# Attention output normalised by group, a centred wo, and x1 turned in 4-byte elements

## The chip, the cores and the metric

The kernel runs on one core of a Trainium2 chip. The metric is the device time of one launch in microseconds. Engines are named as in the profile: PE (TensorE; PEld are its weight loads), DVE (VectorE), ACT (ScalarE), POOL (GpSimd) and SP (SyncE, which here only issues transfers).

## The reference, cut to what matters

Four batches of 1024 tokens of width 256 pass one block: attention of 16 query heads over 4 key and value heads with rotary positions and a causal mask, and then a gated feed-forward net with ternary weights, each with a layernorm before it, a layernorm behind it and a residual.

```python
x = x + layernorm(attention(layernorm(x)))          # o @ Wo + bo, softmax scaled by 1/16
x = x + layernorm(ffn(layernorm(x)))                # w3(sigmoid(w1 x) * (w2 x)), w in {-1, 0, 1}
def layernorm(x, eps=1e-5):
    return (x - mean(x)) / sqrt(var(x) + eps)
```

## The kernel before

The four batches run one after the other; the first three in a loop in which each also does the front part of the next, the last one without it. A batch has 8 token tiles of 128 and 2 halves of 512 tokens, and the 16 heads are 4 groups of 4. The order of the work is a table of steps, computed ahead by `batch_steps` (L99 to L178) and followed by each engine in program order (`run`): an engine does those steps that it has a part in. `spread` lays extra steps between the steps of a group by their cost on PE, and `staged` makes a software pipeline of the output stage.

- Group g (`group_steps`, L81): 12 quads of 4 scores (L522), each followed by an exp on ACT (L721) into `probs`, and behind them 12 `values` (L545) that gather the weighted values of the four heads and their sums, transposed, in a PSUM bank; after each half ACT copies it to `oT` (L731). Between the scores of groups 0 to 2 stand the 36 row maxima of the next group (PE L501 and L504, DVE L874), then the split of the maxima in three parts on DVE (L883 to L891), and `turn_queries_max`, in which PE turns the queries with them (L455, in the bank `psX`) and ACT copies them to `qtb` (L710). In groups 1 and 2 the statistics and the normalisation of the next batch's x lie on DVE beside them (L819, L833).
- Group 3 first has the products with Wqkv of the next batch (L438, L449), then `turn_keys`, and behind that the output stage of tiles 0 to 3 and the first 14 maxima of the next batch's group 0.
- The output stage, by tile (`OUT_STAGES`, L108): `turn_out` turns the tile of `oT` for all 16 heads (PE L562, into bank 2 of `psA`), DVE takes the reciprocal of the sums (L897) and multiplies (`normal`, L904), `turn_back` turns the result (PE L575, `psX`) and ACT copies it (L737), `times_wo` is the product with Wo (PE L583, `psX`), DVE adds the bias (`y`, L911), takes statistics (L915, L920), POOL makes the power -0.5 of the variance (L1033, L1035), DVE normalises (z, L925) and adds x (L933), takes statistics of x1 (L937, L942), POOL again, DVE normalises and scales (xs, L948), ACT makes the upper half in 2-byte elements (L744), POOL the lower (L1082), PE turns both (`turn_x1`, L596) and ACT copies both to `xT` (L749).
- The middle: the same stage for tiles 4 to 7 beside the up products of the first 512 tokens (`up_gate` and `up_other`, PE L611; `gate`, a sigmoid on ACT L756 and a product on DVE L955; `parts`, ACT L766 and POOL L1089). `MID_PRODUCTS` says how many of these products stand in each stage.
- The tail: the up products of the second half, the `down` products (L634), their layernorm and the store, and the rest of the next batch's maxima.

Each engine waits in its own program order, so that a wait on PE holds everything that is behind it in the table. `psX` is a single bank that turned queries, `turn_back`, `times_wo` and the even `down` products use in turn; who writes it next waits for the reader of the use before.

```python
            def times_wo(b, t):
                pe.wait_ge(onT_ready, b * NT + before("turn_back", "times_wo", t))
                if t > 0:
                    pe.wait_ge(y_ready, b * NT + t)
```

## Time and profile before

| | us |
|---|---|
| three runs | 902.31, 902.3, 902.61 |
| median | 902.31 |
| the profiled execution | 902.52 |
| its span in the profile | 900.7 |
| busy: PE, DVE, ACT, POOL | 758.1, 648.5, 501.8, 277.4 |
| copy of oT of half 0 of group 0, batches 0 to 3, at | 83.94, 297.76, 511.6, 722.09 |

The span is the time between the first and the last instruction; the rest of an execution's time lies around it. Busy time is a union: two matmuls that overlap count once, and the ends of matmuls are modelled. The copies of `oT` in the last line mark one place of each batch; from one to the next it is 213.8, 213.8 and 210.5 us. The idle time of an engine is put down to what released it, and the chain of waits follows the work that ended last back through these releases.

### The profile page before, as it was taken

How to read it: one execution, taken by the hardware profiler on the slowest of the kernel's cores; microseconds unless marked ns; L12 is line 12 of the kernel's file. 1: busy time of each engine (PE TensorE's matmuls, PEld its weight loads, DVE VectorE, ACT ScalarE, POOL GpSimd, SP SyncE). 2: the span in 40 equal slices, each digit the busy share in tenths (PEclk: the TensorE clock that was granted, in tenths of full speed). 3: DMA queues.
4: the chain of work that ended last, by engine and by line, in shares of the span. 5: the costliest groups of instructions: out<-in, count | busy, mean ns of one | idle time of the engine just before them, and what ended most of it. 6: DMA issues, size and time to landing. Idle time of an engine off the chain costs nothing.

```text
span 900.7 us, 16953 instructions
## 1 busy us (share of the span) xinstructions
PE 758.1 (84%) x4742; PEld 346.6 (38%) x4742; DVE 648.5 (72%) x1357; ACT 501.8 (56%) x1086; POOL 277.4 (31%) x473
## 2 busy tenths in 40 slices
PE   3669999987796999997877899998779799987875
PEld 2323333443443333353435333344335333333433
DVE  4996789665785788768587778966578678736554
ACT  4417777664333787674352677766443477776341
POOL 2001221213555112114266222121355511124366
PEclk9798999998999999999899999999899999999979
DMA  6130000010003000000000300001000200000001
GB/s 192 35 106 1 2 1 1 2 36 13 1 7 116 22 1 2 1 13 24 13 1 31 114 2 1 1 2 36 13 1 13 82 1 1 2 0 1 1 1 48
DMA packets 19713, 21.24 MB, mean 24 GB/s; under 512 B 2720, under 2 KB 17312, under 8 KB 19616
## 3 DMA queue, kind: packets, MB, share of 16 engines
q1 hardware_dynamic: 19616, 20.06, 7.4%
q8 instruction: 47, 0.77, 0.4%
q14 instruction: 50, 0.41, 0.2%
HBM read 11.67 MB, written 4.19 MB: 18 GB/s over the span
## 4 chain that ended last, share of the span: by engine, by line
PE 55%; DVE 15%; issue 13%; ACT 9%; POOL 6%; DMA 1%; SPq 1%; DVEq 0%; ACTq 0%; POOLq 0%
PE psF L545 15%; PE psA L501 10%; PE psF L522 9%; PE psF L611 7%; DVE pmax L874 6%; ACT probs L721 6%; PE psA L449 4%; PE psX L583 3%; POOL rt L1035 2%; PE psA L504 2%; PE psA L562 2%; POOL outb L1100 1%; DVE z L970 1%; ACT qtb L710 1%; PE psX L455 1%
## 5 line engine op out<-in xcount | busy, mean ns | idle before, releaser
L874 DVE TENSOR_REDUCE pmax<-psA 128x4 f32<-128x512 f32 x576 | 361.1, 682 | 91.4 <-PE psA L504 49.0
L721 ACT ACTIVATE probs<-psF 128x512 f32<-128x512 f32 (+3 forms) x768 | 323.0, 499 | 143.7 <-PE psF L522 142.0
L522 PE MATMUL psF<-qtb,kpad 128*128 128x512 bf16 (+3 forms) x768 | 229.5, 332 | 21.6 <-ACT probs L721 7.4
L501 PE MATMUL psA<-kpad,qta 128*128 128x512 bf16 x576 | 221.6, 392 | 23.6 <-DVE pmax L874 18.1
L1066 POOL TENSOR_SCALAR_AFFINE_SELECT probs<-probs 128x512 f32<-128x512 f32 x128 | 85.9, 671 | 366.8 <-ACT probs L721 366.8
L522 PEld LDWEIGHTS psF<-qtb,kpad 128*128 128x128 bf16 x768 | 73.3, 98 | 123.0 <-ACT probs L721 64.8
L545 PE MATMUL psF<-probs,vones 128*32 128x512 f32 (+3 forms) x1152 | 110.3, 493 | 1.8 <-POOL probs L1066 1.2
L501 PEld LDWEIGHTS psA<-kpad,qta 128*128 128x128 bf16 x576 | 55.1, 98 | 144.5 <-DVE pmax L874 102.4
L1033 POOL TENSOR_SCALAR ve<-mv 128x1 f32<-128x1 f32 (+1 forms) x104 | 21.8, 210 | 175.4 <-DVE mv L920 126.4
L1089 POOL TENSOR_TENSOR probs<-gt,probs 128x512 f16<-128x512 f32 x48 | 55.4, 1155 | 28.1 <-ACT probs L766 28.1
L1035 POOL TENSOR_TENSOR rt<-ve,neghalf 128x1 f32<-128x1 f32 (+1 forms) x104 | 61.0, 587 | 8.7
L611 PE MATMUL psF<-xT,w2T 128*128 128x512 f16 x192 | 50.6, 387 | 6.1 <-DVE gt L955 6.1
L611 PE MATMUL psF<-xT,w1T 128*128 128x512 f16 x192 | 52.7, 400 | 1.6 <-ACT xT L749 1.4
L504 PE MATMUL psA<-maskb,identb 128*128 128x512 bf16 x128 | 50.7, 396 | 0.0
L756 ACT ACTIVATE sg<-psF 128x512 f32<-128x512 f32 x48 | 28.6, 595 | 39.0 <-PE psF L611 39.0
L449 PE MATMUL psA<-wqkv,xnT 128*128 128x384 f32 x128 | 49.1, 508 | 0.3 <-ACT xnT L692 0.3
L545 PEld LDWEIGHTS psF<-probs,vones 128*32 128x32 f32 x1152 | 29.0, 109 | 51.5 <-issue 30.9
L955 DVE SCALAR_TENSOR_TENSOR gt<-psF,sg 128x512 f32<-128x512 f32 x48 | 33.0, 687 | 20.0 <-PE psF L611 8.6
L897 DVE RECIPROCAL rsum<-psA 128x16 f32<-128x16 f32 x32 | 8.1, 254 | 49.7 <-PE psA L562 49.7
L545 PE MATMUL psF<-probs,vlast 128*32 128x512 f32 (+3 forms) x384 | 41.8, 558 | 0.0
L744 ACT ACTIVATE xhl<-xs 128x256 f16<-128x256 f32 x32 | 13.3, 417 | 41.2 <-DVE xs L948 41.2
L840 DVE TENSOR_TENSOR qk<-psA,bqkv 128x320 f32<-128x320 f32 x32 | 15.7, 492 | 28.0 <-PE psA L449 26.8
(99 smaller groups left out, 863.4 us busy)
## 6 DMA issues: line engine op xcount, KB each, us to landing
x_pre<-in_L_attn_x SPq DMA_DIRECT2D x8, 512.0 KB, 4.4
kpad<-ktall SPq DMA_DIRECT2D x64, 64.0 KB, 2.0
x_res<-in_L_attn_x SPq DMA_DIRECT2D x4, 1024.0 KB, 8.0
out<-outb SPq DMA_DIRECT2D x32, 128.0 KB, 1.7
probs<-in_L_ffn_w SPq DMA_DIRECT2D x2, 640.0 KB, 7.8
probs<-in_L_ffn_w SPq DMA_DIRECT2D x1, 704.0 KB, 8.9
wqkv<-in_L_attn_Wq SPq DMA_DIRECT2D x1, 256.0 KB, 4.7
wo<-in_L_attn_Wo SPq DMA_DIRECT2D x1, 256.0 KB, 8.2
```

The lines of the kernel that those rows point to most:

```text
L449: mm = nc.tensor.matmul(psA[:, 1 + t % 2, 0:NQKV], xnT[:, t % 2, k * P:(k + 1) * P], wqkv[:, k, :], start=(k == 0), stop=(k == KT - 1))
L501: mm = nc.tensor.matmul(psA[:, bank, :], qta[:, g % 2, qi * P:(qi + 1) * P], kpad[:, g, :, j * P:(j + 1) * P], start=True, stop=(j < qi))
L504: mm = nc.tensor.matmul(psA[:, bank, :].rearrange("p (h k) -> p h k", h=GH), identb[:], maskb[:].rearrange("p (a k) -> p a k", a=1).to_bro ...
L522: nc.tensor.matmul(psF[:, U % S_BANKS, 0:CH - skip], kpad[:, g, h, j * P:(j + 1) * P], qtb[:, g % 2, c * CH + skip:(c + 1) * CH], start=Tr ...
L545: mm = nc.tensor.matmul(psF[HR * h:HR * h + HR, S_BANKS, skip:CH], v, probs[:, Q % RING, h, 0:CH - skip], start=(j == 0), stop=(j == CB * ...
L611: mm = nc.tensor.matmul(psF[:, bank + k % 2, :], w[:, kt, ht * P:(ht + 1) * P], xT[:, part * KT + kt, cc * CH:(cc + 1) * CH], start=(n == ...
L721: nc.scalar.activation(probs[:, Q % RING, h, 0:n], psF[:, U % S_BANKS, 0:n], ACT.Exp).then_inc(exp_done, 1)
L874: nc.vector.tensor_reduce(pmax[:, qi, :, j], psA[:, max_bank(g, u, banks)[0], :].rearrange("p (h k) -> p h k", h=GH), AX.X, ALU.max).then_ ...
L955: nc.vector.scalar_tensor_tensor(out=gt[:, k % 2, :], in0=psF[:, 2 + k % 2, :], scalar=HS / XS, in1=sg[:, k % 2, :], op0=ALU.mult, op1=ALU ...
L1035: nc.gpsimd.tensor_tensor(rt[:, cols], ve[:, cols], neghalf[:, cols], ALU.pow).then_inc(rstd_done, 1)
L1066: nc.gpsimd.affine_select(out=v, in_=v, compare_op=ALU.is_ge, fill=0.0, base=0, pattern=[[0, GH], [1, P]], channel_multiplier=-1).then_inc ...
L1089: nc.gpsimd.tensor_tensor(hT[:, cc, 1, ht, :], gt[:, k % 2, :], hT[:, cc, 0, ht, :], ALU.subtract).then_inc(lo_ready, 1)
```

## The change

The output stage is cut differently, in four points.

- *By group.* `turn_out` turns one half (512 tokens) of one group as soon as it is in `oT`, which becomes a ring of four; DVE normalises it at once into `on`, which now holds all tokens. `BESIDE` puts these steps among the scores: of group g's half 0 behind quad 9 of g, of half 1 behind quad 1 of g + 1. `turn_back` turns the columns of two groups for a half, the first two in group 2, the others in group 3 and in the middle (`turned_back`). All of them go through `psX`, and `x_read` makes each use wait for the reader of the one before. The copies behind `turn_back` take 512 elements each, 4 in a batch.
- *wo without its mean.* At the start ACT takes from each row of wo, and from the bias, its mean over the columns (`centre`), so y has mean zero without more ado. The bias is a third product in `times_wo`, over one row. ACT squares y with a running sum (`y_square`), copies it, and POOL makes the power of the sum; DVE's addition of the bias, its statistics and z fall away, and `add_x` is one fused instruction.
- *x1 turned in 4-byte elements.* PE turns xs as it is (two blocks for four), ACT copies the turned tile to the upper half of `xT` in 2-byte elements, and DVE subtracts that from the turned tile (`lower`). POOL has no part in it any more.
- *The table.* `OUT_STAGES` has 8 steps for 13 with a longest lag of 3 for 6, and each of the 10 stages of the middle has one product.

The diff, cut to its core:

```diff
-MID_PRODUCTS = (1, 1, 0, 0, 2, 2, 1, 1, 1, 1)
+MID_PRODUCTS = (1, 1, 1, 1, 1, 1, 1, 1, 1, 1)
...
+BESIDE = {(g, 9): [("turn_out", g, 0)] for g in range(NG - 1)}
+BESIDE |= {(g, 10): [("normal", g, 0)] for g in range(NG - 1)}
+BESIDE |= {(g + 1, 1): [("turn_out", g, 1)] for g in range(NG - 1)}
+BESIDE |= {(g + 1, 2): [("normal", g, 1)] for g in range(NG - 1)}
+BESIDE |= {(2, 4): [("turn_back", 0, 0)], (2, 6): [("turn_back", 0, 1)]}
...
+        steps += [(0, x) for x in BESIDE.get((g, qd), [])]
...
-OUT_STAGES = [("turn_out", 0), ("split_x", 5), ("residual", 3), ("turn_x1", 6), ("times_wo", 2),
-              ("y_spread", 2), ("add_x", 3), ("y_mean", 2), ("normal", 0), ("scaled", 4), ("turn_back", 1),
-              ("x1_spread", 3), ("x1_mean", 3)]
+OUT_STAGES = [("turn_x1", 3), ("times_wo", 0), ("add_x", 1), ("y_square", 0), ("scaled", 2),
+              ("x1_spread", 1), ("lower", 3), ("x1_mean", 1)]
+def turned_back(b_pair, c):
+    return [[("turn_out", NG - 1, c)], [("normal", NG - 1, c)], [("turn_back", b_pair, c)]]
...
-    i = max(order.index(x) for x in (("score", NG - 1, NQ - 1, GH - 1), ("turn_x1", CB - 1))) + 1
+    i = max(order.index(x) for x in (("score", NG - 1, NQ - 1, GH - 1), ("lower", CB - 1))) + 1
...
-    for stage, n, m in zip(staged(range(CB, NT), OUT_STAGES), MID_PRODUCTS, MID_MAXIMA):
+    for stage, n, m in zip(turned_back(1, 1) + staged(range(CB, NT), OUT_STAGES), MID_PRODUCTS, MID_MAXIMA):
...
-                  [("turn_weights", n) for n in range(2 * KT)] + [("quantise", 2)]
+                  [("turn_weights", n) for n in range(2 * KT)] + [("centre", k) for k in range(KT + 1)] + [("quantise", 2)]
...
-        oT = sb("oT", [P, NG, T])
-        on = sb("on", [P, 2, D])
-        onT = sb("onT", [P, 2, KT * P])
-        rsum = sb("rsum", [P, NH])
+        oT = sb("oT", [P, O_RING, CH])
+        o_both = sb("o_both", [P, 2, KT * T])
+        on = o_both[:, 0, :].rearrange("p (t d) -> p t d", d=D)
+        onT = o_both[:, 1, :].rearrange("p (k n) -> p k n", k=KT)
+        rsum = sb("rsum", [P, CB * GH])
...
+        def x1_turned(t):
+            return psA[:, A_BANKS - 1, 0:D]
...
+            def x_read(b, *step):
+                name, *args = x_before(*step) or ("down",)
+                if name == "turn_queries":
+                    pe.wait_ge(qta_ready, b * NG + (args[0] + 1))
+                elif name == "turn_queries_max":
+                    pe.wait_ge(qtb_ready, b * NG + (args[0] + 1))
+                elif name == "turn_out":
+                    pe.wait_ge(on_ready, FROM + b * NG * NC + (args[0] * NC + args[1] + 1))
+                elif name == "turn_back":
+                    pe.wait_ge(onT_ready, b * KT * NC + (args[0] * NC + args[1] + 1))
+                elif name == "times_wo":
+                    pe.wait_ge(y_ready, b * NT + (args[0] + 1))
+                else:
+                    pe.wait_ge(z2_ready, FROM + b * NT)
...
+            def turn_out(b, g, c):
+                pe.wait_ge(oT_ready, b * NG * NC + (g * NC + c + 1))
+                x_read(b, "turn_out", g, c)
+                for n in range(CB):
+                    mm = nc.tensor.transpose(psX[:, n * P:(n + 1) * P],
+                                             oT[:, (g * NC + c) % O_RING, n * P:(n + 1) * P], ident[:])
+                mm.then_inc(ot_mm, 1)
+            def turn_back(b, k, c):
+                pe.wait_ge(on_ready, FROM + b * NG * NC + ((NG // KT * (k + 1) - 1) * NC + c + 1))
+                x_read(b, "turn_back", k, c)
+                for n in range(CB):
+                    mm = nc.tensor.transpose(psX[:, n * P:(n + 1) * P], on[:, c * CB + n, k * P:(k + 1) * P], ident[:])
+                mm.then_inc(ont_mm, 1)
+            def times_wo(b, t):
+                pe.wait_ge(onT_ready, b * KT * NC + ((KT - 1) * NC + t // CB + 1))
+                x_read(b, "times_wo", t)
+                nc.tensor.matmul(psX[:, 0:D], ones[0:1, 0:P], bo_row[:], start=True, stop=False)
+                for k in range(KT):
+                    mm = nc.tensor.matmul(psX[:, 0:D], onT[:, k, t * P:(t + 1) * P],
+                                          wo[:, k, :], start=False, stop=(k == KT - 1))
+                mm.then_inc(wo_mm, 1)
+            def turn_x1(b, t, nxt):
+                pe.wait_ge(xs_ready, b * NT + (t + 1))
...
-                for part in range(2):
-                    for k in range(KT):
-                        i = part * KT + k
-                        mm = nc.tensor.transpose(psA[:, 2, :].bitcast(F16)[:, i * P:(i + 1) * P],
-                                                 xhl[:, t % 2, part, k * P:(k + 1) * P], identh[:])
+                for k in range(KT):
+                    mm = nc.tensor.transpose(x1_turned(t)[:, k * P:(k + 1) * P],
+                                             xs[:, t % 2, k * P:(k + 1) * P], ident[:])
                 mm.then_inc(x2T_mm, 1)
...
-            pe.wait_ge(weights, 16 * 2)
+            pe.wait_ge(centred, KT + 1)
...
+                act.wait_ge(ot_mm, FROM + b * NG * NC + max(0, C - O_RING + 1))
+                nc.scalar.activation(oT[:, C % O_RING, :], psF[:, S_BANKS, :], copy).then_inc(oT_ready, 1)
+            def turn_back(b, k, c):
+                act.wait_ge(ont_mm, FROM + b * KT * NC + (k * NC + c + 1))
+                act.wait_ge(wo_mm, FROM + b * NT)
+                nc.scalar.activation(onT[:, k, c * CH:(c + 1) * CH], psX[:, :], copy,
                                      scale=float(D) ** -0.5).then_inc(onT_ready, 1)
-            def split_x(b, t):
-                act.wait_ge(xs_ready, b * NT + (t + 1))
-                act.wait_ge(x2T_mm, FROM + b * NT + max(0, t - 1))
-                nc.scalar.activation(xhl[:, t % 2, 0, :], xs[:, t % 2, :], copy).then_inc(xh_ready, 1)
+            def y_square(b, t):
+                act.wait_ge(wo_mm, FROM + b * NT + (t + 1))
+                act.wait_ge(y_squared, b * NT + t)
+                nc.scalar.activation(ysq[:], psX[:, 0:D], ACT.Square, scale=float(D) ** -0.5,
+                                     accum_out=yss[:, t:t + 1]).then_inc(y_squared, 1)
+                act.wait_ge(x1_ready, FROM + b * NT + max(0, t - 1))
+                nc.scalar.activation(y[:, t % 2, :], psX[:, 0:D], copy).then_inc(y_ready, 1)
             def turn_x1(b, t):
                 act.wait_ge(x2T_mm, FROM + b * NT + (t + 1))
                 act.wait_ge(up_mm, FROM + b * NK)
-                nc.scalar.activation(xT[:, :, t * P:(t + 1) * P],
-                                     psA[:, 2, :].bitcast(F16)[:, 0:2 * KT * P].rearrange("p (i n) -> p i n", n=P),
-                                     copy).then_inc(x2T_ready, 1)
+                nc.scalar.activation(xT[:, 0:KT, t * P:(t + 1) * P],
+                                     x1_turned(t).rearrange("p (i n) -> p i n", n=P), copy).then_inc(xh_ready, 1)
...
+            def centre(b, k):
+                if k == 0:
+                    act.wait_ge(weights, 16 * 2)
+                    act.wait_ge(zero_set, 1)
+                v, n = (wo[:, k, :], P) if k < KT else (bo_row[:], 1)
+                nc.scalar.activation(ysq[0:n, :], v, copy, scale=-1.0 / D,
+                                     accum_out=wmean[0:n, k:k + 1]).then_inc(w_mean, 1)
+                act.wait_ge(w_mean, k + 1)
+                nc.scalar.activation(v, v, ACT.Identity, bias=wmean[0:n, k:k + 1], scale=1.0).then_inc(centred, 1)
...
+            def turn_out(b, g, c):
+                dve.wait_ge(ot_mm, FROM + b * NG * NC + (g * NC + c + 1))
+                dve.wait_ge(on_ready, FROM + b * NG * NC + (g * NC + c))
+                sums = psX[:, :].rearrange("p (h r) -> p h r", r=HR)[:, :, HD:HD + 1]
                 nc.vector.reciprocal(rsum[:].rearrange("p (h a) -> p h a", a=1), sums).then_inc(rsum_ready, 1)
-            def normal(b, t):
-                acc = psA[:, 2, :].rearrange("p (h r) -> p h r", r=HR)
-                dve.wait_ge(rsum_ready, b * NT + (t + 1))
-                dve.wait_ge(ont_mm, FROM + b * NT + max(0, t - 1))
-                nc.vector.tensor_tensor(on[:, t % 2, :].rearrange("p (h d) -> p h d", d=HD), acc[:, :, 0:HD],
-                                        rsum[:].rearrange("p (h a) -> p h a", a=1).to_broadcast([P, NH, HD]),
-                                        ALU.mult).then_inc(on_ready, 1)
-            def times_wo(b, t):
-                dve.wait_ge(wo_mm, FROM + b * NT + (t + 1))
-                dve.wait_ge(z_ready, FROM + b * NT + max(0, t - 1))
-                nc.vector.tensor_tensor(y[:, t % 2, :], psX[:, 0:D], bo_b[:], ALU.add).then_inc(y_ready, 1)
-            def y_spread(b, t):
-                dve.wait_ge(y_ready, b * NT + (t + 1))
-                nc.vector.bn_stats(bn2[:, t, :], y[:, t % 2, :]).then_inc(y_bn, 1)
-            def y_mean(b, t):
-                dve.wait_ge(y_bn, b * NT + (t + 1))
-                past_waits(dve)
-                nc.vector.bn_aggr(mv2[:, t, :], bn2[:, t, :]).then_inc(y_stats, 1)
-            def residual(b, t):
-                dve.wait_ge(y_rstd, b * NT + (t + 1))
-                dve.wait_ge(x1_ready, FROM + b * NT + max(0, t - 1))
-                nc.vector.tensor_scalar(z[:, t % 2, :], y[:, t % 2, :], mv2[:, t, 0:1], rt2[:, t:t + 1],
-                                        ALU.subtract, ALU.mult).then_inc(z_ready, 1)
+            def normal(b, g, c):
+                acc = psX[:, :].rearrange("p (t h r) -> p t h r", h=GH, r=HR)
+                dve.wait_ge(rsum_ready, b * NG * NC + (g * NC + c + 1))
+                dve.wait_ge(ont_mm, FROM + b * KT * NC)
+                nc.vector.tensor_tensor(
+                    on[:, c * CB:(c + 1) * CB, g * GH * HD:(g + 1) * GH * HD].rearrange("p t (h d) -> p t h d", d=HD),
+                    acc[:, :, :, 0:HD],
+                    rsum[:].rearrange("p (t h a) -> p t h a", t=CB, a=1).to_broadcast([P, CB, GH, HD]),
+                    ALU.mult).then_inc(on_ready, 1)
...
-                dve.wait_ge(z_ready, FROM + b * NT + (t + 1))
-                nc.vector.tensor_tensor(x1[:, t, :], z[:, t % 2, :], x_res[:, t, :], ALU.add).then_inc(x1_ready, 1)
+                dve.wait_ge(y_ready, b * NT + (t + 1))
+                dve.wait_ge(y_rstd, b * NT + (t + 1))
+                nc.vector.scalar_tensor_tensor(out=x1[:, t, :], in0=y[:, t % 2, :], scalar=rt2[:, t:t + 1],
+                                               in1=x_res[:, t, :], op0=ALU.mult, op1=ALU.add).then_inc(x1_ready, 1)
...
+            def lower(b, t):
+                dve.wait_ge(xh_ready, b * NT + (t + 1))
+                dve.wait_ge(up_mm, FROM + b * NK)
+                nc.vector.tensor_tensor(xT[:, KT:2 * KT, t * P:(t + 1) * P],
+                                        x1_turned(t).rearrange("p (i n) -> p i n", n=P),
+                                        xT[:, 0:KT, t * P:(t + 1) * P], ALU.subtract).then_inc(x2T_ready, 1)
...
-            def split_x(b, t):
-                pool.wait_ge(xh_ready, b * NT + (t + 1))
-                nc.gpsimd.tensor_tensor(xhl[:, t % 2, 1, :], xs[:, t % 2, :], xhl[:, t % 2, 0, :],
-                                        ALU.subtract).then_inc(xl_ready, 1)
```

The first place where the order matters is PE's at the start of the middle, behind the last values of group 3. Before:

```order
L562 MATMUL psA<-ident,oT 128x128 x4
L611 MATMUL psF<-xT,w1T 128x512 x4
L558 REGISTER_ALU
L562 MATMUL psA<-ident,oT 128x128 x4
L611 MATMUL psF<-xT,w2T 128x512 x4
L575 MATMUL psX<-ident,on 128x128 x2
L558 REGISTER_ALU
L562 MATMUL psA<-ident,oT 128x128 x4
L583 MATMUL psX<-wo,onT 128x256 x2
L575 MATMUL psX<-ident,on 128x128 x2
L562 MATMUL psA<-ident,oT 128x128 x4
```

and with the change (`o_both` holds `on` and `onT`):

```order
L596 MATMUL psX<-ident,oT 128x128 x4
L642 MATMUL psF<-xT,w1T 128x512 x4
L642 MATMUL psF<-xT,w2T 128x512 x4
L602 REGISTER_ALU
L605 MATMUL psX<-ident,o_both 128x128 x4
L635 REGISTER_ALU
L642 MATMUL psF<-xT,w1T 128x512 x4
L609 REGISTER_ALU
L611 MATMUL psX<-bo_row,ones 128x256
L613 MATMUL psX<-wo,o_both 128x256 x2
L642 MATMUL psF<-xT,w2T 128x512 x4
```

One turned half and one turn_back stand where four of each did, and a product with the bias row is in front of each product with wo.

The second is DVE's at the end of group 0, around the split of the maxima. Before:

```order
L874 TENSOR_REDUCE pmax<-psA 128x4
L882 ISA
L883 TENSOR_REDUCE negm<-pmax 128x32
L884 REGISTER_ALU
L885 CAST tok<-negm 128x8x4
```

and with the change:

```order
L938 RECIPROCAL rsum<-psX 128x16
L912 REGISTER_ALU
L915 TENSOR_REDUCE pmax<-psA 128x4
L923 ISA
L924 TENSOR_REDUCE negm<-pmax 128x32
...
L932 TENSOR_TENSOR tok<-negm,tok 128x8x4
L944 ISA
L945 TENSOR_TENSOR o_both<-psX,rsum 128x4x64
```

The reciprocal of the group's first half is in front of the last maximum, and its product behind the split.

## Rows read from the trace of the kernel before

**Rows 1.** The page, part 1: busy us, share of the span and instructions
```profile
PE 758.1 (84%) x4742; PEld 346.6 (38%) x4742; DVE 648.5 (72%) x1357; ACT 501.8 (56%) x1086; POOL 277.4 (31%) x473
```

**Rows 2.** Second batch by stretch: us, busy PE, PEld, DVE, ACT, POOL, then PEclk, DMA
```profile
285.40:316.00 30.60, 28.84 (x202) 10.85 (x199) 23.42 (x41) 21.69 (x52) 5.94 (x9) 1.00 0.23 75
...
316.00:347.10 31.10, 29.93 (x204) 11.29 (x204) 26.58 (x57) 22.98 (x52) 7.54 (x12) 1.00 0.01 2
...
399.30:435.70 36.40, 29.01 (x193) 14.02 (x192) 21.57 (x55) 17.81 (x40) 11.32 (x24) 0.91 0.10 26
435.70:462.00 26.30, 18.16 (x100) 10.33 (x100) 19.39 (x47) 11.62 (x23) 12.51 (x24) 1.00 0.02 6
```

**Rows 3.** Timeline at the end of group 1: DVE and then PE
```profile
344.95 0.30 DVE L891 TENSOR_TENSOR tok<-negm,tok 128x32 bf16<-128x32 f32 x1
...
345.38 0.62 PE L455 MATMUL psX<-identb,tok 128*128 128x128 bf16 x8
```

**Rows 4.** The chain of waits, group 3, in order of time: start, us, what
```profile
402.54 0.46 PE psA L562 x4
...
418.02 1.85 PE psF L545 x16
...
426.68 0.68 POOL xhl L1082
...
428.01 3.15 PE psF L545 x16
...
432.89 1.98 PE psF L611 x8
```

**Rows 5.** The chain of waits in the middle, the same columns
```profile
443.65 0.86 PE psX L583 x4
...
446.80 0.86 PE psX L583 x4
...
457.87 1.12 POOL probs L1089
```

**Rows 6.** Groups of instructions on DVE, by line: busy and mean ns, then idle before
```profile
L874 DVE TENSOR_REDUCE pmax<-psA 128x4 f32<-128x512 f32 x576 | 361.1, 682 | 91.4 <-PE psA L504 49.0 <-PE psA L501 42.2
...
L948 DVE TENSOR_SCALAR xs<-x,mv,rt 128x256 f32<-128x256 f32 x32 | 20.3, 636 | 3.7 <-POOL rt L1035 3.6
...
L933 DVE TENSOR_TENSOR x<-z,x_res 128x256 f32<-128x256 f32 x32 | 18.5, 579 | 0.2
...
L925 DVE TENSOR_SCALAR z<-y,mv,rt 128x256 f32<-128x256 f32 x32 | 15.2, 476 | 1.2
...
L911 DVE TENSOR_TENSOR y<-psX,bo_b 128x256 f32<-128x256 f32 x32 | 13.5, 421 | 8.3 <-PE psX L583 7.7
...
L937 DVE BATCH_NORM_STATS2 bn<-x 128x6 f32<-128x256 f32 x32 | 13.3, 416 | 0.0
...
L904 DVE TENSOR_TENSOR on<-psA,rsum 128x256 f32<-128x256 f32 x32 | 13.3, 416 | 0.6
...
L897 DVE RECIPROCAL rsum<-psA 128x16 f32<-128x16 f32 x32 | 8.1, 254 | 49.7 <-PE psA L562 49.7
...
L942 DVE BATCH_NORM_AGGREGATE mv<-bn 128x2 f32<-128x6 f32 x32 | 5.7, 179 | 3.9 <-DVE bn L937 3.5
```

**Rows 7.** ACT's timeline at both ends of the middle, then groups of ACT and POOL
```profile
435.73 0.60 ACT L731 ACTIVATE oT<-psF 128x512 f32<-128x512 f32 x1 [2.63 <-PE psF L545]
...
461.65 0.60 ACT L749 ACTIVATE xT<-psA 128x512 f16<-128x512 f16 x1
...
L1035 POOL TENSOR_TENSOR rt<-ve,neghalf 128x1 f32<-128x1 f32 (+1 forms) x104 | 61.0, 587 | 8.7
...
L1082 POOL TENSOR_TENSOR xhl<-xs,xhl 128x256 f16<-128x256 f32 x32 | 22.8, 713 | 0.1
...
L737 ACT ACTIVATE onT<-psX 128x256 f32<-128x256 f32 x32 | 12.4, 387 | 38.9 <-PE psX L575 38.9
...
L776 ACT ACTIVATION_READ_ACCUMULATOR oT<-probs 128x1 f32 x3 | 0.6, 190 | 0.0
```

122 lines of the change are left out of this document (40 added, 82 removed).

## The prediction

> **What bounds the kernel now.** The page comes first: PE is busy 84% of the span, DVE 72%, ACT 56% [rows 1]. No average decides here, since a batch has stages with different limits, so I read the stretches of the second batch next [rows 2]. In attention group 0 (285.4 to 316.0) PE is busy 28.84 of 30.60 us and DVE 23.42; in group 1 (316.0 to 347.1), where the statistics of the next batch run beside it, PE 29.93 and DVE 26.58 of 31.10. In the second part of group 3 (399.3 to 435.7), where the first four token tiles go through the output stage, PE falls to 29.01 of 36.40, and in the middle (435.7 to 462.0, the other four tiles) to 18.16 of 26.30. So PE sets the pace in the groups, and waits set a good part of the other two stretches: 7.4 us in one and 8.1 us in the other, per batch.
>
> Then the order of events at the end of group 1 [rows 3]: DVE ends the split of the maxima at 345.25, and PE turns the next queries at 345.38, 0.13 us later. There DVE is as late as PE. The groups are bound by both, and whatever is put on either shows.
>
> Then the chain of waits in group 3 and the middle [rows 4, 5]. It runs through turn_out (0.46 us for four turned blocks), through POOL's split of x1 (0.68), after which PE can turn x1, and on to the first product of the up stage at 432.89. In the middle it runs through times_wo (0.86 each, started at 443.65 and at 446.80) and ends in POOL's queue, where a 1.12 us `parts` stands in front of the split of x1. The last x1 tile reaches xT at 461.65 + 0.60 = 462.25; the stretch began with the copy of oT at 435.73 [rows 7], so four tiles take 26.5 us.
>
> **The change, priced.** *DVE.* Today a tile costs ten instructions [rows 6]: reciprocal 0.25, `on` 0.42, y 0.42, its statistics 0.42 and 0.18 (the same two instructions as for x1), z 0.48, x1 0.58, statistics of x1 0.42 and 0.18, xs 0.64, in all 3.98 us. Afterwards y, its statistics and z are gone; one fused multiply-add with two SBUF inputs takes the place of z and x1, and I price it at 0.58 as the x1 row; `lower` reads PSUM and writes 256 elements, 0.42 as the `on` row; reciprocal and `on` keep their sizes but run per half group. That is 0.25 + 0.42 + 0.58 + 0.42 + 0.18 + 0.64 + 0.42 = 2.91, so 1.07 us less for each of 32 tiles, 34 us of DVE in all. Most of it is not on the path.
>
> *Groups 0 to 2.* Six of eight turned halves and two turn_backs now stand among the scores. Each turned half is 0.46 us of PE [rows 4] and 0.25 + 0.42 = 0.67 us of DVE. In group 0 there is one, and DVE has 7 us to spare: PE's 0.46, call it 0.5. In groups 1 and 2 there are two each, with DVE as late as PE: 2 x 0.67 = 1.34 each, the turn_backs of group 2 (0.46 each) beside it. One more stands at the start of group 3, behind the products of the next batch: 0.5. In group 0 and 1 `normal` is queued on DVE behind the split, and turn_queries_max waits for both: this is inside the 0.67. Sum **+3.7 us per batch**. The bounds: 0 if the groups have slack, and 7 x 0.46 + 5 x 0.67 = 6.6 if PE and DVE add up. In the last batch DVE has less to do and PE's 7 x 0.46 = 3.2 rules; I keep 3.7.
>
> *Group 3, second part.* From the turn_out at 402.54 to the first up product at 432.89 [rows 4] DVE has about four tiles x 3.98 + fourteen maxima x 0.68 (the next batch's) = 25.4 us of work in 30.4, mostly in sequence with PE and POOL. Afterwards 4 x 2.24 + one half 0.67 + 9.5 = 19.1, some 6.3 us less, and the split leaves POOL, whose 0.71 us [rows 7] stood between xs and PE; together 7.0. Against it: each times_wo has one more matmul, over the bias row, 256 columns wide in 4-byte elements, so half of the 0.86 of the two there are [rows 5], 0.43 x 4 = 1.7. And psX is now emptied by ACT: square (0.39, as the 256-element copy), the read of its accumulator (0.19) and a copy (0.39), behind an exp, where DVE took 0.42. Between the first two times_wo PE has one score to do, so it waits some 2.0 us more than now. 7.0 - 1.7 - 2.0 = **-3.3 per batch**. Bounds: -7.0, and +1.7 if the waits for ACT come at each tile.
>
> *The middle.* I follow the new order from the start of oT's copy, with a handover between two engines at 0.12, as in [rows 3]. Copy 0.60, turn_out 0.46, reciprocal 0.25, `on` 0.42, the up product that PE has in between 0.86, turn_back 0.46, a 512-element copy 0.60 as for oT, five handovers: the first times_wo starts at about +4.3. Then each tile is times_wo 1.29, square 0.39, read 0.19, copy 0.39 and handovers, 2.6 us, with a product inside the wait; now they follow at 3.15 [rows 5]. The last times_wo ends at about +13.4. From there the last tile needs square and read 0.58, POOL's power 0.59 [rows 7], add 0.58, statistics 0.60, power 0.59, xs 0.64, turn 0.30, copy 0.39, `lower` 0.42, one `parts` of 1.12 ahead on POOL and twelve handovers: 7.3 us. So xT is complete at +20.7, against 26.5. ACT's sigmoids and hT copies stand ahead of the last turns' copies; I count them at 1.6. Result **-4.2 per batch**. Bounds: -5.8, and -1.0 when the pace stays at 3.15 (1.6) and ACT's queue costs twice what I count.
>
> On one point row and rule say more than the sum. xs takes 0.64 on average [rows 6] although it handles as many elements as `on` (0.42). The Trainium skill (GPSIMD Engine Reference, Specifications) has GpSimd share its SBUF interfaces with VectorE, with contention for DVE instructions with two SBUF inputs or in a two-port mode. By that rule 32 GpSimd splits less would also shorten xs and the add, a gain beyond my sum; the new add keeps two SBUF inputs, so it stays exposed.
>
> *Start.* Six ACT instructions centre wo and the bias, in a stretch where ACT waits for PE and DVE's maxima set the pace. Under cover they cost nothing; I count +0.5 for PE's new wait. Without cover: 3 x (0.39 + 0.19 + 0.39) = 2.9 once.
>
> *The clock.* At 428.01 sixteen values matmuls take 3.15 us, where they took 1.85 at 418.02, so the granted clock is at 1.2 and not 2.4 GHz; PE had waited for POOL's split before (426.68) [rows 4]. Such stretches occur in each batch. That the wait goes may spare some, and new waits may bring others: up to 2 us per batch either way, for the range only.
>
> **Sum.** 4 x (3.7 - 3.3 - 4.2) + 0.5 = -14.7. The profiled execution took 902.5 us (span 900.7 and 1.8 around it), 0.2 above the median of 902.31: 902.5 - 14.7 = 887.8, so **888 us**. A difference of 0.2%, 1.8 us, is about what can be told from none.
>
> **Rivals.** *Free room in the groups.* PE's busy time there is of modelled ends; PEld is busy 11.29 of 31.10 [rows 2]. If PE has gaps, and DVE's 4.5 us idle of group 1 take the 1.34, the +3.7 goes: 887.8 - 14.8 = 873. Against it: the 0.13 us of [rows 3]. The Trainium skill (Perfetto Trace Analysis, Identifying the Most-Contended Engine) calls matmul busy time a poor measure, as matmuls are pipelined; by it this rival is the likelier. Chance 0.14.
>
> *ACT takes PE's time (slower).* Place: psX in group 3, emptied by ACT in program order, behind up to three exps of 512 elements, 0.6 each as oT's copy. If each of four tiles waits 1.75 us there (0.55 for the longer read, two exps), the 7.0 are eaten and the bias rows remain, +1.7; in the middle 4 x 0.55 plus ACT's sigmoids leave -1.0. 3.7 + 1.7 - 1.0 = +4.4 per batch, 902.5 + 17.6 + 0.5 = 920.6. It decides against the change from about 1 us more of wait per tile in group 3 than I count (3.8 gained / 4 tiles). For it: ACT already makes PE wait in the groups. Against it: ACT is busy only 17.81 of 36.40 there. Chance 0.15.
>
> *The middle does not end earlier.* `parts` on POOL, the gates and the next maxima could hold the up products, so that -4.2 becomes 0: 902.5 + 4 x 0.4 + 0.5 = 904.6. Against it: today the product waits for xT itself. Chance 0.11, half of it within 0.2%.
>
> **How the numbers follow.** The forecast has 0.60, with its own range of 878 to 899 (clock and bounds). The whole range 872 to 906 takes in the free room and the unmoved middle, and leaves out most of the ACT case and little else. Faster 0.60 + 0.14 = 0.74, same 0.06, slower 0.15 + 0.05 = 0.20.
>
> **What would show it.** Groups 1 and 2 longer by 1 to 1.6 us each with the new transposes in the chain; group 3 shorter by some 3; from the copy of oT to the last `lower` 22 us and not 26.5; times_wo at a pace near 2.6; DVE busy about 615 us, POOL about 255. Groups of the same length would be the free room; PE idle before times_wo of over 2 us at each tile, put down to the copy of y, the ACT case; a first product of tile 6 of the up stage at the old distance behind oT the last rival.

## The result

The changed kernel takes **919.2 us** (913.23 to 919.38, 4 runs), the kernel before 902.46 beside it (902.3 to 904.08, 4 runs). The ratio is 1.016, with a 95% interval of 1.0139 to 1.0181. The change makes the kernel slower by 16.7 us. I had forecast 888.0 and a range of 872 to 906, so the sign and the range were both wrong.

The profiled execution took 919.28 us. The first fence is from the page of the changed kernel: busy time by engine, then PE's busy share and the granted clock in 40 slices.

```profile
PE 781.6 (85%) x4742; PEld 360.5 (39%) x4742; DVE 611.0 (67%) x1261; ACT 506.5 (55%) x1143; POOL 255.2 (28%) x441
...
PE   3669999978887999988887899998779799998885
...
PEclk9989999988999999998899999997999999998899
```

DVE and POOL have lost what I priced: 648.5 to 611.0 us (615 forecast) and 277.4 to 255.2 (255 forecast) [rows 1]. PE has gained 23.5 us. The mean granted clock over the span fell from 0.962 to 0.951.

The same two stretches as in [rows 2], in the second batch of the changed kernel, with the busy times in the same order:

```profile
404.00:444.80 40.80, 32.14 (x177) 14.13 (x177) 16.29 (x38) 17.59 (x46) 8.70 (x20) 0.83 0.11 27
444.80:470.00 25.20, 20.73 (x85) 10.44 (x86) 14.21 (x30) 12.19 (x30) 10.49 (x20) 0.93 0.01 1
```

The second part of group 3 lasts 40.8 us, where it lasted 36.4. PE is busy 32.14 us in it, with 3.1 us more than before, at a clock of 0.83 and not 0.91. DVE's busy time in it fell from 21.57 to 16.29 us. The middle is shorter by 1.1 us only.

Over all batches I measured from the oT copy that ends one stage to the one that ends the next. Each figure is a difference of spans (before 900.7, after 917.2); the last column is the run without the bias row, told of below:

| stretch | forecast | change | change without the bias row |
|---|---|---|---|
| groups 1 and 2, four batches | +10.7 | +6.6 | +6.7 |
| group 3, with its start | -11.2 | **+19.4** | -6.7 |
| middle, tail and next group 0 | -15.3 | -8.4 | -13.75 |
| start, first group 0 | +1.0 | -1.1 | -0.6 |
| sum | -14.8 | +16.5 | -14.3 |

Groups of instructions in the changed kernel: line, engine, operation, count, then busy and mean ns, then idle time before them and what ended it.

```profile
L613 PE MATMUL psX<-wo,o_both 128*128 128x256 f32 x128 | 41.2, 450 | 0.0
L611 PE MATMUL psX<-bo_row,ones 1*128 1x256 f32 x64 | 24.0, 457 | 11.5 <-ACT o_both L765 5.7 <-ACT y L775 5.7
...
L627 PE MATMUL psA<-ident,xs 128*128 128x128 f32 x64 | 14.9, 321 | 28.2 <-DVE xT L979 24.4 <-DVE xs L973 3.8
...
L957 DVE SCALAR_TENSOR_TENSOR x<-y,rt,x_res 128x256 f32<-128x256 f32 x32 | 15.4, 480 | 49.6 <-POOL rt L1064 49.6
...
L772 ACT ACTIVATE ysq<-psX 128x256 f32<-128x256 f32 x32 | 12.2, 381 | 25.6 <-PE psX L613 25.6
L775 ACT ACTIVATE y<-psX 128x256 f32<-128x256 f32 x32 | 12.2, 380 | 0.0
```

The product with the bias row is two instructions per tile. PE waits before it for ACT, in all 11.5 us, and later before turn_x1 for `lower` on DVE, 24.4 us.

Last, the timeline of PE at one tile of the middle: start, duration, and in brackets idle time before.

```profile
458.77 0.59 PE L642 MATMUL psF<-xT,w1T 128*128 128x512 f16 x2
459.29 0.69 PE L611 MATMUL psX<-bo_row,ones 1*128 1x256 f32 x2
459.92 1.13 PE L613 MATMUL psX<-wo,o_both 128*128 128x256 f32 x4
461.02 0.41 PE L627 MATMUL psA<-ident,xs 128*128 128x128 f32 x2
...
459.29 0.29 PEld L611 LDWEIGHTS psX<-bo_row,ones 1*128 1x128 f32 x2 [0.42 <-issue]
459.92 0.73 PEld L613 LDWEIGHTS psX<-wo,o_both 128*128 128x128 f32 x4 [0.33 <-issue]
```

Ends are modelled, so I read starts. From the start of the bias pair (the two instructions of the bias product) to the start of the product with wo it is 0.63 us, where I had priced 0.43. The weight load behind the bias pair does not run ahead beside it: the loader stands idle for 0.33 us and starts together with the matmul.

### The profile page after: what moved, and what is told of

Read it like the earlier page. It is cut to its first block and busy times, and to the rows that moved or that the text cites. A ratio compares the mean times of both kernels' runs of the same rounds, so it can differ in the third digit from the quotient of the medians.

```text
span 917.2 us, 16850 instructions
## 1 busy us (share of the span) xinstructions
PE 781.6 (85%) x4742; PEld 360.5 (39%) x4742; DVE 611.0 (67%) x1261; ACT 506.5 (55%) x1143; POOL 255.2 (28%) x441
## 5 line engine op out<-in xcount | busy, mean ns | idle before, releaser
L563 PE MATMUL psF<-qtb,kpad 128*128 128x512 bf16 (+3 forms) x768 | 228.9, 336 | 16.6 <-issue 5.1
L563 PEld LDWEIGHTS psF<-qtb,kpad 128*128 128x128 bf16 x768 | 74.1, 99 | 111.7 <-ACT probs L750 48.2
L545 PE MATMUL psA<-maskb,identb 128*128 128x512 bf16 x128 | 50.3, 393 | 0.0
L786 ACT ACTIVATE sg<-psF 128x512 f32<-128x512 f32 x48 | 28.6, 596 | 38.4 <-PE psF L642 38.4
L957 DVE SCALAR_TENSOR_TENSOR x<-y,rt,x_res 128x256 f32<-128x256 f32 x32 | 15.4, 480 | 49.6 <-POOL rt L1064 49.6
L586 PE MATMUL psF<-probs,vlast 128*32 128x512 f32 (+3 forms) x384 | 44.2, 585 | 0.0
L613 PE MATMUL psX<-wo,o_both 128*128 128x256 f32 x128 | 41.2, 450 | 0.0
L627 PE MATMUL psA<-ident,xs 128*128 128x128 f32 x64 | 14.9, 321 | 28.2 <-DVE xT L979 24.4
L611 PE MATMUL psX<-bo_row,ones 1*128 1x256 f32 x64 | 24.0, 457 | 11.5 <-ACT o_both L765 5.7
```

What stands on the lines that cost most here:

```text
L545: mm = nc.tensor.matmul(psA[:, bank, :].rearrange("p (h k) -> p h k", h=GH), identb[:], maskb[:].rearrange("p (a k) -> p a k", a=1).to_bro ...
L563: nc.tensor.matmul(psF[:, U % S_BANKS, 0:CH - skip], kpad[:, g, h, j * P:(j + 1) * P], qtb[:, g % 2, c * CH + skip:(c + 1) * CH], start=Tr ...
L586: mm = nc.tensor.matmul(psF[HR * h:HR * h + HR, S_BANKS, skip:CH], v, probs[:, Q % RING, h, 0:CH - skip], start=(j == 0), stop=(j == CB * ...
L613: mm = nc.tensor.matmul(psX[:, 0:D], onT[:, k, t * P:(t + 1) * P], wo[:, k, :], start=False, stop=(k == KT - 1))
```

## The experiments

My theory after the result was the slower rival: psX, emptied by ACT, holds PE. Its own rival was that the matmul over the bias row does. The runs fall in four sets. The kernels of one set shared a chip and the runs of before there; the medians of before are 903.34, 902.48, 902.05 and 903.03 us, so a difference across sets carries about 1 us of doubt. The ratios that follow are to before in the same set.

### The parts, one at a time

`a_only` is the kernel before with the division by group, in the shorter table of stages that it allows, and none of the other parts; `b_only` has the centred wo, the bias row, ACT's square and copy of y, and the fused add; `c_only` has x1 turned in 4-byte elements, one stage earlier, and split behind the turn. The parts of the diff are those shown ahead of the prediction. `lower_first` is the changed kernel with another order on DVE:

```diff
-OUT_STAGES = [("turn_x1", 3), ("times_wo", 0), ("add_x", 1), ("y_square", 0), ("scaled", 2),
-              ("x1_spread", 1), ("lower", 3), ("x1_mean", 1)]
+OUT_STAGES = [("turn_x1", 3), ("times_wo", 0), ("lower", 3), ("add_x", 1), ("y_square", 0), ("scaled", 2),
+              ("x1_spread", 1), ("x1_mean", 1)]
```

> The kernel before with the division by group alone (turned halves beside the scores, through psX); Wo, the bias, y's statistics on DVE and the split of x1 on ACT and POOL stay as they were. Theory 'groups': the moved steps cost 6.6 us in all (groups 1 and 2 of the changed kernel are 0.6 to 0.7 us longer in batches 0 to 2, 0.8 and 1.9 in batch 3), and the output stage, with four turn_outs and four turn_backs fewer on PE per half, gains 1 to 2 us per batch: 900 to 906. Rival 'group 3 suffers': the serial use of psX by turn_back and all times_wo already costs the 19 us there: 915 or more.

Measured: 903.95 us against 903.34, ratio 1.0019 (1.0007 to 1.0031). Groups 1 and 2 are longer by about 0.7 and 0.9 us each, group 3 is shorter by 1.5 to 2.9.

> The kernel before with the centred Wo alone: bias row as a product on PE, square and copy of y on ACT, one fused add on DVE. Theory 'ACT empties psX late': y comes 1.0 us (two ACT instructions and a read) behind PE and behind the exps, for 0.42 on DVE, and each times_wo is 0.43 longer: 32 x 0.43 = 14 us of PE, of which half shows, and waits of about 1 us at each tile of group 3, less about 10 us for the shorter chain to xs: 905 to 920. Rival 'the shorter DVE work wins': 890 to 900.

Measured: 922.12 us, ratio 1.0203 (1.0179 to 1.0227). This part alone is more than the whole loss, and the time is above the ranges of both theories.

> The kernel before with x1 turned in 4-byte elements alone, one stage earlier, lower on DVE where the change has it. Theory 'lower is queued': PE's next turn_x1 waits for lower, which stands on DVE behind an add, a normalisation and statistics; PE's wait before turn_x1 stays at some 20 us in all (19.1 before behind POOL's split) or grows, time 898 to 906. Rival 'POOL's split was the brake': its 0.71 and ACT's copy leave the chain, 885 to 895.

Measured: 906.17 us, ratio 1.0046 (1.0026 to 1.0066), at the upper end of the theory. In three batches group 3 is longer by 2.2 to 2.8 us, and what lies behind it, the middle first, is shorter by about 1.

> The changed kernel with lower in front of add_x, scaled and x1_spread in each stage of the table; nothing else. Theory 'lower is queued' (PE waited 24.4 us for it before turn_x1): most of that wait goes, 906 to 912, and the longest waits of 1.4 to 2.8 us vanish. Rival 'the wait is only moved' (lower itself waits for PE and ACT and now holds the DVE instructions behind it): 917 to 922.

Measured: 916.45 us, ratio to before 1.0165 (1.0138 to 1.0193), which can't be told from the change; it lies between the ranges of the theory and of its rival. PE's wait before turn_x1 has in the main changed its name, 26.4 us for xs where there were 28.2, of them 24.4 for `lower`:

```profile
L627 PE MATMUL psA<-ident,xs 128*128 128x128 f32 x64 | 14.5, 312 | 26.4 <-DVE xs L973 26.4
```

### Bias row or ACT

`no_bias` is the changed kernel without the bias row, and bo is left out of its output:

```diff
-                nc.tensor.matmul(psX[:, 0:D], ones[0:1, 0:P], bo_row[:], start=True, stop=False)
...
-                                          wo[:, k, :], start=False, stop=(k == KT - 1))
+                                          wo[:, k, :], start=(k == 0), stop=(k == KT - 1))
```

> The changed kernel without the bias row: the product with wo starts with its first weight tile, and bo is left out of the output (the only thing left out). Theory (the late emptying and longer filling of psX makes the loss): a pair of matmuls over the bias row holds PE for 0.62 us, 32 times, in all 20 us of PE. Those of the first four tiles of a batch lie among scores in group 3, which lasts 62 us where it lasted 57.6 before, those of the last four on the path of the middle. If all is on the path, 919 - 20 = 899; I take half to three quarters, so 904 to 909, and group 3 at 59.5 to 60.5. Rival (ACT's reading alone makes the loss, PE's extra row fills time in which PE would wait for ACT anyway): within 4 us of 919, group 3 still 61 to 62.

Measured: 890.63 us (888.48 to 893.53), ratio 0.9884 (0.9861 to 0.9908). By the medians the row costs 28.6 us, 0.89 per tile (24.9 by the two ratios, 30.8 by the spans of the two profiled runs), more than the 0.62 x 32 = 19.8 of its pairs. Both theories had expected a smaller gain. PE's waits in this kernel:

```profile
L612 PE MATMUL psX<-wo,o_both 128*128 128x256 f32 x128 | 34.7, 393 | 11.5 <-ACT o_both L764 5.7 <-ACT y L774 5.7
```

They are the very same 5.7 + 5.7 us for ACT as with the row. So ACT's emptying of psX is not what the row's loss is made of.

`copy_first` empties psX with the copy and takes the square from SBUF:

```diff
-                nc.scalar.activation(ysq[:], psX[:, 0:D], ACT.Square, scale=float(D) ** -0.5,
+                nc.scalar.activation(y[:, t % 2, :], psX[:, 0:D], copy).then_inc(y_ready, 1)
+                act.wait_ge(y_ready, b * NT + (t + 1))
+                nc.scalar.activation(ysq[:], y[:, t % 2, :], ACT.Square, scale=float(D) ** -0.5,
                                      accum_out=yss[:, t:t + 1]).then_inc(y_squared, 1)
...
-                nc.scalar.activation(y[:, t % 2, :], psX[:, 0:D], copy).then_inc(y_ready, 1)
```

> The changed kernel with y copied out of psX first and the square taken from the copy in SBUF: psX comes free after one ACT instruction (0.38 us) instead of after square, accumulator read and copy (0.95), ACT's work is the same, and the statistic comes 0.38 us later. Theory (psX is emptied late): PE's idle time before the product with wo put down to ACT (11.5 us in the run of the change) falls by some 0.57 in each wait, 32 tiles, at most 18 us; half of it is on the path, so 909 to 915. Rival (what counts is when ACT reaches y at all behind its exps, not how many instructions it then needs, or the later statistic costs what the earlier release gives): within 3 us of 919.

Measured: 922.43 us, ratio 1.0221 (1.0202 to 1.0239). The wait for y fell from 5.7 to 4.2 us, the wait before turn_x1 rose from 28.2 to 33.0, and nothing was gained. The theory's 909 to 915 was wrong, and the result is just above the rival's 916 to 922.

`b_dve` and `y_on_dve` have no bias row and still add the bias: DVE empties psX with one add, as before the change, of a bias that is centred in all partitions, and ACT squares y from SBUF. `b_dve` is this on the kernel before, `y_on_dve` on the changed one. The edit on DVE, as `y_on_dve` has it:

```diff
+            def times_wo(b, t):
+                dve.wait_ge(wo_mm, FROM + b * NT + (t + 1))
+                if t >= 2:
+                    dve.wait_ge(y_squared, b * NT + (t - 1))
+                nc.vector.tensor_tensor(y[:, t % 2, :], psX[:, 0:D], bo_b[:], ALU.add).then_inc(y_ready, 1)
```

> The kernel before with the mean of wo and bo taken out at the start, but no bias row: DVE empties psX with one add of the centred bias (0.42, as before), ACT squares y from SBUF with its accumulator, and the fused multiply-add replaces z and x1. Nothing is left out. Against the kernel before DVE loses the statistics of y (0.60) and z (0.48) per tile, PE and POOL keep their work, ACT gets square and read (0.57). Theory (the loss of the change lies in psX emptied by ACT and the bias row, the shorter DVE chain is a gain): about 1 us per tile off the chain from y to x1 of the second half, with 4 tiles of the middle in part in parallel: 1 to 3 us per batch, 892 to 900. Rival (ACT's extra work in group 3 is what hurts, wherever psX is read): 905 or more, group 3 above 58.5.

Measured: 891.78 us (890.07 to 892.91), ratio 0.9881 (0.9859 to 0.9902).

> The changed kernel (division by group, x1 turned in 4-byte elements, wo centred) with psX emptied by DVE in one add of the centred bias and no bias row; ACT squares y from SBUF. Nothing is left out. Theory: what the row and ACT's reading cost (part b alone came out 18.8 above before) goes, what remains are the division by group (+0.6 when alone) and the 4-byte turn (+2.8 when alone) against the gain of the shorter DVE chain (2 to 8): 898 to 906, group 3 near 58. Rival (in the whole change the loss is from the parts together: ACT's copies of the turned x1 and its square behind the exps): 910 or more, group 3 above 60.

Measured: 891.75 us (886.78 to 892.04), ratio 0.9868 (0.9835 to 0.9902), better than forecast. The centred wo and the fused add are a gain of over 10 us (`b_dve` to before) when the bias doesn't go through PE.

### How the row costs 28.6 us

`bias_128` keeps the matmul with its columns and type, over 128 partitions:

```diff
-                nc.tensor.matmul(psX[:, 0:D], ones[0:1, 0:P], bo_row[:], start=True, stop=False)
+                nc.tensor.matmul(psX[:, 0:D], ident[:], bo_b[:], start=True, stop=False)
```

> The changed kernel with the bias added in psX by a matmul of the same size and type (256 columns, 4 bytes) but over 128 partitions (the identity against the centred bias in every partition) instead of one. Nothing is left out. Leaving the row out gave 28.6 us (919.2 to 890.6) where the row's own 0.62 us x 32 make 19.8. Theory A (the row costs because it holds PE, and by what the time held does to the following waits): the time held is the same, so 915 to 922. Theory B (part of the cost is that only one of 128 rows of the array works, which the chip answers with a lower granted clock): the 8.8 us beyond the row's own time goes, 906 to 912, with about 25 us less at half clock than the 91.6 of the run of the change.

Measured: 897.18 us (895.53 to 899.36), ratio 0.9935 (0.9911 to 0.9959). A matmul with 128 times as many rows makes the kernel 22.0 us **faster** than the one over a single row. Theory A had 915 to 922, B 906 to 912; both were too high. The timeline of one tile:

```profile
230.78 0.30 PEld L611 LDWEIGHTS psX<-bo_b,ident 128*128 128x128 f32 x2 [0.47 <-ACT y L775]
...
231.10 0.84 PEld L613 LDWEIGHTS psX<-wo,o_both 128*128 128x128 f32 x4
231.31 1.03 PE L613 MATMUL psX<-wo,o_both 128*128 128x256 f32 x4
```

Here the product's weights load from 231.10 on, 0.21 us ahead of its matmul at 231.31, and the loader has no gap. From start to start 10 of the 32 pairs take 0.43 us. The others take 0.51 to 0.54 but for one that meets a change of the clock; most of them are like this one, where the loader had to wait before the pair. With one row it is 0.59 to 0.63 at full clock.

The row costs more than its own pair shows. The same place in the second batch, first over 128 rows and then in the changed kernel, with the matmul ahead of the pair and the one behind the product:

```profile
412.60 0.38 PE L545 MATMUL psA<-maskb,identb 128*128 128x512 bf16 x1
412.82 0.59 PE L611 MATMUL psX<-bo_b,ident 128*128 128x256 f32 x2
413.25 1.03 PE L613 MATMUL psX<-wo,o_both 128*128 128x256 f32 x4
414.11 0.38 PE L563 MATMUL psF<-qtb,kpad 128*128 128x512 bf16 x1
...
419.55 0.38 PE L545 MATMUL psA<-maskb,identb 128*128 128x512 bf16 x1
419.86 0.69 PE L611 MATMUL psX<-bo_row,ones 1*128 1x256 f32 x2
420.48 1.13 PE L613 MATMUL psX<-wo,o_both 128*128 128x256 f32 x4
421.45 0.38 PE L563 MATMUL psF<-qtb,kpad 128*128 128x512 bf16 x1
```

From L545 to L563 it is 1.51 us over 128 rows and 1.90 over one: 0.09 more ahead of the pair, 0.19 in it and 0.11 in the product behind it. In other tiles the difference is 0.19 or 0.24; at the last tile of the middle it is nothing, since there the kernel over 128 rows has a wait of 0.37 us instead.

`bias_f16` splits the bias into two f16 halves:

```diff
+                nc.tensor.matmul(psX[:, 0:D], identh[:], bo_hi[:], start=True, stop=False)
+                nc.tensor.matmul(psX[:, 0:D], identh[:], bo_lo[:], start=False, stop=False)
```

> The changed kernel with the bias added by two matmuls in 2-byte elements over 128 partitions (the f16 identity against the upper and the lower half of the centred bias, split once at the start). Nothing is left out. Theory A (time held on PE sets the cost, about 1.4 times itself): 2 x 0.11 us instead of 0.62, so 0.22 x 32 x 1.4 = 10 us above the kernel without a bias row (890.6), 898 to 903. Rival (each extra pair of matmuls with its weight loads costs the same whatever the element size): 912 or more.

Measured: 896.48 us (891.91 to 898.49), ratio 0.9932 (0.9911 to 0.9954), below the 898 to 903 of theory A, and not to be told from `bias_128`. Its pair takes 0.22 us as forecast.

> The kernel before with the part on wo alone (centred wo, ACT squares and copies y from psX, fused multiply-add), but without the bias row; bo is left out of the output. With the row this part came out 18.8 us above before (922.1 against 903.3). Theory (the row is the whole loss, and ACT's reading of psX costs little): 22 to 30 us less than with the row, 892 to 900. Rival (ACT's reading out of psX costs by itself when xT still waits for POOL's split): 905 or more, PE's idle time put down to ACT's y above 5 us.

`b_no_bias`, the part on wo alone without the row (bo left out): 893.86 us, ratio 0.9915 (0.9886 to 0.9944). With the row that part was 922.12. So the row costs about 28 us in either kernel. ACT reading psX costs too little to be told: the interval overlaps that of `b_dve`, where DVE reads it (0.9859 to 0.9902). In this pair of kernels the clock has a small part: all 32 pairs of `b_only` run at full clock, and the time at half clock, 71.2 us with the row and 61.5 without, can make at most 4.9 us. From the matmul ahead of the bias pair (or, without the row, of the product with wo) to the one behind that product it is 24 us more in all, summed over the 32 tiles, of 28.6 between the spans.

> The version with psX emptied by DVE with the centred bias and the division by group (891.75), with the lowering of the turned x1 put ahead of the next tile's add, scaling and statistics on DVE. Nothing is left out. Theory (with the bias row gone, the wait for the turned x1 in xT, 24.0 us in all before PE's next turn, is on the path of the middle): 885 to 890. Rival (as in the whole change, where the same move only turned that wait into one for xs): within 2 us of 891.75.

`y_dve_lower` is `y_on_dve` with the order of `lower_first`: **883.39 us** (882.29 to 886.82), ratio 0.9784 (0.976 to 0.9809). The edit that gave nothing in the changed kernel now gives 8.4 us, more than forecast. It does not shorten PE's wait before turn_x1 (34.2 us in `y_on_dve`, 35.1 here), and the time at half clock fell from 71.8 to 59.9 us, so up to 6.0 us of the gain can be the clock's; how the rest comes is not shown.

### Rows in the instruction or data in the rows

`bias_z128`, `bias_z64` and `bias_z32` are the changed kernel with the bias in partition 0 of a tile, zeros in the other partitions, and the first 128, 64 or 32 partitions named; for 128:

```diff
-                nc.tensor.matmul(psX[:, 0:D], ones[0:1, 0:P], bo_row[:], start=True, stop=False)
+                nc.tensor.matmul(psX[:, 0:D], ones[0:128, 0:P], bo_z[0:128, :], start=True, stop=False)
```

> The changed kernel with the bias matmul over 128 partitions as all ones against a tile that has the centred bias in partition 0 and zeros in the other 127. Nothing is left out. Theory A (the number of rows that the instruction names makes the cost): as with the identity and the bias in all partitions, 894 to 900, the pair of matmuls at 0.43 us from start to start and some 58 us at half clock. Theory B (the share of the array that multiplies something other than zero decides, through the granted clock): the pair at 0.43, but half clock near 90 us and a time of 910 to 916.

> As bias_z128, over 64 partitions. Theory A1 (any matmul on fewer than 128 rows keeps the next weight load from going ahead beside it): the pair at 0.62 us, 9 to 12 us of held time above the 128 rows; if the clock too falls as with one row, 915 to 922. Theory A2 (the cost falls with the rows): about half way, 904 to 910.

> As bias_z128, over 32 partitions. Theory A1 (any matmul on fewer than 128 rows): like 64 and like one row, pair at 0.62 us, 915 to 922. Theory A2 (cost falls with the rows): 910 to 916, above bias_z64. A result near 897 would say that only a single row is special.

Measured, with the runs they belong beside (the pair from start to start at full clock; the time of the profiled run's span at half clock, which is twice the share missing from the mean granted clock; the figures in the expectations are some 2 us higher, 91.6 for 89.5):

| partitions of the bias matmul | median, us | ratio | pair | half clock | span |
|---|---|---|---|---|---|
| none | 890.63 | 0.9884 | | 61.7 | 886.4 |
| 128, identity | 897.18 | 0.9935 | 0.43 to 0.54 | 55.7 | 897.3 |
| 128, ones and zeros | 901.37 | 0.9984 | 0.43 to 0.54 | 58.8 | 899.8 |
| 64 | 911.83 | 1.0132 | 0.60 to 0.63 | 65.7 | 908.5 |
| 32 | 918.25 | 1.0184 | 0.59 to 0.62 | 80.0 | 914.0 |
| 1 (the change) | 919.20 | 1.0160 | 0.59 to 0.63 | 89.5 | 917.2 |

The number of rows named decides: with 127 rows of zeros the time is near that of the identity, 1.4 us above the range of theory A and 8.6 below that of B. It is 4.2 us above the identity, clear of both intervals; of the 2.5 us between the two spans all lies before the end of the first group 0, and none in group 3 or behind it. The step in time held is between 128 and 64 rows, as A1 says: 0.43 and 0.62 us where PE had no wait before. In time, 32 rows fall in A1's range and 64 rows, at 911.83, between those of A1 and A2, and the stretches at half clock grow over all of the range. The two together: from 128 rows to 64 it is 0.19 x 32 = 6.1 us held, plus at most half of the 6.8 us more at half clock, 9.5 in all, where the spans differ by 8.7 and the medians by 10.5. From 128 to 1 it is 6.1 + 15.3 = 21.4, where the spans differ by 17.4. The 6.1 is somewhat low, as the matmuls on both sides of the pair show above, and half the added time at half clock is a bound from above, since PE is not always what the others wait for. How the two share the loss is therefore an estimate.

How the clock falls can be seen at one place, the first two products of the second batch. `no_bias` first:

```profile
400.87 1.10 PE L612 MATMUL psX<-wo,o_both 128*128 128x256 f32 x4 [1.63 <-ACT o_both L764]
...
403.60 1.10 PE L612 MATMUL psX<-wo,o_both 128*128 128x256 f32 x4 [1.42 <-ACT y L774]
```

Then `bias_128`:

```profile
405.67 0.67 PE L611 MATMUL psX<-bo_b,ident 128*128 128x256 f32 x2 [1.63 <-ACT o_both L765]
...
408.84 0.67 PE L611 MATMUL psX<-bo_b,ident 128*128 128x256 f32 x2 [1.42 <-ACT y L775]
```

Then the changed kernel:

```profile
409.73 0.67 PE L611 MATMUL psX<-bo_row,ones 1*128 1x256 f32 x2 [1.63 <-ACT o_both L765]
...
413.37 1.19 PE L611 MATMUL psX<-bo_row,ones 1*128 1x256 f32 x2 [1.42 <-ACT y L775]
414.48 2.08 PE L613 MATMUL psX<-wo,o_both 128*128 128x256 f32 x4
```

The waits are 1.63 and 1.42 us in all three. In the changed kernel the clock stands at its lower level from 411.3 on for 6.8 us, so the second pair takes 1.11 from start to start; `bias_z64` and `bias_z32` fall there too. Windows of 10 us that begin 2.7 us before the first pair, `bias_128` and then the change, show the granted clock (1.00 and 0.71):

```profile
403.00:413.00 10.00, 6.90 (x44) 3.94 (x43) 0.48 (x1) 5.00 (x12) 1.50 (x4) 1.00 0.32 80
```

```profile
407.00:417.00 10.00, 6.96 (x31) 3.76 (x32) 0.48 (x1) 3.82 (x8) 0.75 (x2) 0.71 0.32 80
```

So at this place the same two waits cost the clock only where a matmul on 64 rows or fewer lies between them. Over the four batches the clock is down at the second pair in four with 1 or 32 rows and in three with 64, and in none without the row or with 128. It is no strict rule: in the third batch of `bias_128` the clock fell between the two pairs, for 3.4 us. The fourth batch, where the first wait is 0.78 us, is the one in which 64 rows kept it.

### The division by group, once more

> The fastest version so far (883.4: division by group, x1 turned in 4-byte elements with its lowering ahead of the next add, centred wo, bias added by DVE) without the division by group. Nothing is left out. Alone that part cost 1.7 us (ratio 1.0019), groups +6.6 and group 3 and the middle about -5. If the parts add up: 881 to 884. Rival (with the other parts in place the whole turned halves moved back into group 3 and the middle are now on the path): 886 to 892, with groups 1 and 2 at 31.15 and 30.9 and group 3 and the middle longer by over 2.5 us a batch.

`bc_dve_lower`, which is `y_dve_lower` without the division by group, took 883.67 us (883.12 to 886.42), ratio 0.9803 (0.9778 to 0.9829), against 0.9784. The two intervals overlap for the most part, so that part of the change is worth nothing that can be measured. Alone (`a_only`) it takes 7.9 us from group 3 and puts 7.3 on groups 1 and 2. Here, in the two profiled runs, it puts 6.5 us on groups 1 and 2 and 3.1 on group 3, and takes 5.3 behind it. Both kernels beat the one before and the change: `y_dve_lower` is 18.7 us below before (902.05 to 883.39), `bc_dve_lower` 19.4 (903.03 to 883.67).

## Why the prediction was wrong, point by point

**The failed step: the bias row.** I priced it at "0.43 x 4 = 1.7" in group 3 and put the same 0.43 into the 1.29 of each times_wo in the middle, 13.8 us in all. It costs 28.6. Of the 31.2 us between forecast and result it explains 14.8. I took the price from the product with wo, whose matmuls name 128 rows. With 128 rows each tile does hold PE 0.43 us longer than without the row, and the whole costs 6.6 us (4.6 by the ratios), since some of it fills waits: at the last tile of the middle PE waits 0.81 us without the row and 0.37 with 128 rows, and the sum is the same. With one row the pair holds PE for 0.62 and not 0.43, as no weight load runs beside it, the matmuls on both sides come up to 0.20 us later in all, and the clock falls at waits at which it mostly held otherwise. The Trainium skill has a rule for the first half: TensorEngine Tiling (Array Packing), Key Properties, says that "Changing tiling mode (not just tile) drains the TensorE". I take a matmul on 64 or fewer rows between matmuls on 128 for such a change of mode. The table's step from 0.43 to 0.62 between 128 and 64 rows, with none between 64, 32 and 1, agrees with that, and so do the 0.09 us ahead of the pair and the 0.11 behind it; that the mode is the reason is argued and not shown.

**Group 3.** Forecast -2.8 per batch with its start (-3.3 + 0.5) and measured +4.85. Without the row it comes to -1.7, where my sum without the row would be -4.5. The term for ACT was not far off: 2.0 us priced, a wait of 1.42 for y and in most batches one of 1.63 for the turned half measured. The rest of the miss is that I counted 7.0 us less of DVE's and POOL's work as if it lay in sequence with PE. In the kernel before PE was already busy 29.01 of 36.40 us there [rows 2], which leaves 7.4 us for all waits together, and a saving of 7.0 would have had to empty nearly all of them. I had read that number and did not hold the term against it. My 25.4 us of DVE's work is also more than the 21.57 that it is busy there, since I added durations of instructions that overlap a little. What kept most of those waits is seen in part only: PE's 11.5 us for ACT before times_wo are new (0.4 in the kernel before), and its wait before turn_x1 went from POOL to DVE and grew (19.1 us in the kernel before, 28.2 now).

**The middle.** Forecast -4.2, measured -1.5 from the copy of oT at 444.78 to the end of the last `lower` at 469.75, 25.0 us against 26.5. The pace of the products came as forecast: 449.97, 452.56 and 455.15, 2.6 us apart. But the first started 5.2 us behind the copy where I had 4.3, and the fourth 4.1 us behind the third: two up products and a turn_x1 lie between them, and that turn_x1 waited 0.29 us for an xs of 1.23 us. With the fourth's own 1.7 us for 1.29 this makes the 2.7 us by which my sum was off. Behind the fourth it took 8.7 us, with the 1.6 for ACT's queue forecast as 8.9, but not by the way I had it. I had let `lower` cost its own 0.42 us with nothing ahead of it. In fact it stands on DVE behind the next tile's add, scaling and statistics, and PE's next turn waited 2.81 us for it. The following rows are of this stretch, DVE and PE first and then POOL:

```profile
456.77 1.23 DVE L973 TENSOR_SCALAR xs<-x,mv,rt 128x256 f32<-128x256 f32 x1
...
459.81 0.41 DVE L973 TENSOR_SCALAR xs<-x,mv,rt 128x256 f32<-128x256 f32 x1 [0.44 <-POOL rt L1064]
...
465.54 0.41 PE L627 MATMUL psA<-ident,xs 128*128 128x128 f32 x2 [2.81 <-DVE xT L979]
```

```profile
456.70 1.16 POOL L1112 TENSOR_TENSOR probs<-gt,probs 128x512 f16<-128x512 f32 x1
```

That the order of DVE's queue matters is shown by `y_dve_lower`: `lower` ahead of the add gives 8.4 us once the row is gone, though not by a shorter wait of PE. The 1.23 beside POOL's product, against 0.41 alone, is the contention of which the prediction spoke (the Trainium skill, GPSIMD Engine Reference, Specifications), and the traces agree: in the changed kernel 8 of the 32 xs take 1.23 us, each beside a `parts` of POOL, one takes 0.72 beside POOL's masking of the probabilities, and 23 take 0.41. In the kernel before 4 took 1.23 beside `parts` and 12 took 0.75 beside the split. So the split that left did slow xs, but the gain beyond the sum did not come, because xs now meets `parts` twice as often: 0.625 us on average for 0.636. The fused add, at 0.48, is cheaper than the 0.58 that I gave it.

**Groups 0 to 2.** The +3.7 per batch was too high: in the first three batches groups 1 and 2 are each longer by 0.62 to 0.67 us, some 0.33 per turned half and not 0.67 (0.8 and 1.9 in the last batch). The free-room rival was right by half. PE and DVE both find room for part of the work, though PE showed as busy for 29.93 of 31.10 us there [rows 2]. The Trainium skill (Perfetto Trace Analysis, Identifying the Most-Contended Engine) calls matmul busy time a poor measure, and the trace agrees. So a time of 0.13 us between two events at the end of a group did not mean that every added nanosecond shows.

**The start.** Forecast +1.0 with the first group 0, measured -1.1; it carries nothing.

**The rivals.** "ACT takes PE's time" gave 920.6, within 1.4 us of the result, and it is refuted all the same. It wanted PE idle for over 2 us before times_wo at each tile. There are 5.7 us for y in the whole run, in four waits of 1.42, they are there just as well in the kernel that takes 890.6, and shortening ACT's hold of psX gave nothing. A number that fits is no evidence for its mechanism. "The middle does not end earlier" was nearer the truth than my step, but it is 1.5 us shorter.

**The clock.** I allowed 2 us per batch either way, for the range only. Stretches at half clock grew from 68.2 to 89.5 us, up to 10.6 us of PE time in all or 2.7 per batch, and in one direction. The allowance was too small and hung on waits alone; what PE runs between the waits counts as well.

What stays open: that the clock falls after few rows at the same waits is a fact of these runs, and why is not explained; how much of the row's cost is the clock's is known by bounds only; and how the saved DVE time of group 3 was lost beyond the waits named was not tried one by one.

## What to carry to other kernels

Don't price a matmul by its columns and type alone: one that names 64 rows or fewer among matmuls of 128 keeps the next weights from loading ahead and can cost the clock. A bias that looks free as a one-row matmul was cheaper here over 128 partitions against the identity, and cheapest in the add that empties PSUM anyway (891.75 us). Hold every saving against the idle time that the bottleneck engine has in that stretch, and ask of a new instruction what stands ahead of it in its queue.

## What the hardware showed

- 32 pairs of a one-row matmul cost 28.6 us, the same pairs over 128 rows 6.6 us.
- A pair in 4-byte elements and 256 columns, with no wait ahead of it, takes 0.43 us from start to start over 128 rows, and 0.62 over 64, 32 and 1, with the weight loader idle for 0.33 behind it.
- With waits of 1.63 and 1.42 us in the second batch the granted clock stayed at its upper level in the kernels with 128 rows or no bias matmul, and fell for 6.8 us in the change; in the third batch it fell once with 128 rows too, for 3.4 us.
- Zeros in 127 of 128 rows made no difference of that kind: 58.8 us at half clock against 55.7.
- DVE's scaling of 128x256 elements (xs) took 0.41 us by itself, 0.75 beside POOL's split of 128x256 and 1.23 beside POOL's product of 128x512.
